# Centring two groups at once in layer 0's normalisation, as four 64x64 tiles, with one group's column parities exchanged

### What does this kernel compute?

```python
x = x + _L0_conv_ref(_gn(x), ...)      # _gn: mean and variance per pair of channels
x = x + _L1_conv_ref(_gn(x), ...)

def _L0_conv_ref(z, ...):
    zn = _ln(z, ln_in_w, ln_in_b)      # over the 64 channels of each position
    a = m * sigmoid(zn @ w_ag + b_ag) * (zn @ w_ap + b_ap)
    b = m * sigmoid(zn @ w_bg + b_bg) * (zn @ w_bp + b_bp)
    p = einsum('bikc,bjkc->bijc', a, b)
    g = sigmoid(zn @ w_g + b_g)
    return (_ln(p, ...) @ w_z + b_z) * g
```

### What was edited?

Centring is done at every even step for two positions of the order, `n` and `n + 1`. Each is two 64x64 f32 tiles of 512 columns: a group whose unit is not split keeps its parities, and a group whose unit is split has its even-column channels written to partitions 64 to 127 and its odd-column channels to 0 to 63. The order of the groups becomes 0, 2, 1, 3, 4, 6, 5, 7 and so on, so that each pair has one group of either kind and together they use all four quarters of the array. The wait for a free bank becomes `sq_ready` of `n - 1` for the pair, where it was `n - 2` for one group. The exchanged group stays exchanged until the projections and the output gate, which write to the other bank of their pair; groups 0 and 1 of the gate are projected by parity instead of whole.

```diff
@@ -330,6 +330,20 @@
 
             return PS[:, 1 + n % 3, :]
 
+        def group_of(n):
+
+            return n ^ 3 if n % 4 in (1, 2) else n
+
+        def crossed(g):
+
+            return int(g // 2 % 2 in SPLIT_ROWS[0])
+
+        assert all(split_rows(0, u) == crossed(2 * u) for u in range(UB))
+
+        def group_rows(g):
+
+            return XT[:, g * GR:(g + 1) * GR, :].rearrange("p r n -> p (r n)")
+
         def spread_banks(n):
 
             return PS[:, 4 + n % 2 * 2:6 + n % 2 * 2, 0:2 * P]
@@ -599,11 +613,14 @@
             round_of = [t for t in range(NT) for _ in range(ROUNDS[t])]
             spreads = [entry for entry in SPREADS if entry[1] < NT - 1]
             for step in range(max(NG + SUMS_LAG, spreads[-1][0] + 1)):
-                if step < NG:
+                if step < NG and step % 2 == 0:
                     n = step
-                    reached(pe, sq_ready, n - 2)
-                    mm(cs_bank(n), cs, XT[:, n * GR:(n + 1) * GR, :].rearrange("p r n -> p (r n)")
-                       ).then_inc(mm1_done, 1)
+                    reached(pe, sq_ready, n - 1)
+                    for m in range(n, n + 2):
+                        for q in range(2):
+                            rows, to = (slice(h * CH, (h + 1) * CH) for h in (q, q ^ crossed(group_of(m))))
+                            last = mm(cs_bank(m)[to, :], cs[rows, rows], group_rows(group_of(m))[rows, :])
+                    last.then_inc(mm1_done, 2)
                 n = step - SUMS_LAG
                 if 0 <= n < NG:
                     square_sums(round_of[n], n - FIRST[round_of[n]])
@@ -658,7 +675,8 @@
                                 ends = r == 0 and i == 0, r == PR - 1 and i == 2
                                 for t in range(2):
                                     half_rows = slice(t * CH, (t + 1) * CH)
-                                    last = mm(PS[:, 2 * s + t, r * QW:(r + 1) * QW], x[half_rows, :],
+                                    bank = 2 * s + (t ^ crossed(g) if layer == 0 else t)
+                                    last = mm(PS[:, bank, r * QW:(r + 1) * QW], x[half_rows, :],
                                               w[half_rows, (2 * q + t) * QW:(2 * q + t + 1) * QW],
                                               ends[0] and not begun, ends[1] and (layer == 0 or begun))
                             else:
@@ -670,17 +688,18 @@
                         last.then_inc(proj_done[layer], 1)
 
                 def project_gate(g):
-                    if layer == 0 and g < AHEAD:
+                    if g < AHEAD and not crossed(g):
                         for r in range(GR):
                             last = rows_times(PS[:, g, :], g, r, E_G)
                         last.then_inc(g_done, 1)
-                    elif layer == 0:
+                    else:
+                        at = g % 2 * GR * CH if g < AHEAD else 0
                         for r in range(GR):
                             hi, lo = (half(g, i)[:, r * P:(r + 1) * P] for i in range(2))
                             for i, (x, w) in enumerate(((hi, w_hi), (hi, w_lo), (lo, w_hi))):
                                 for q in range(2):
                                     rows = slice(q * CH, (q + 1) * CH)
-                                    last = mm(PS[:, q, r * CH:(r + 1) * CH], x[rows, :],
+                                    last = mm(PS[:, q ^ crossed(g), at + r * CH:at + (r + 1) * CH], x[rows, :],
                                               w[rows, E_G + q * CH:E_G + (q + 1) * CH], i == 0, i == 2)
                         last.then_inc(g_done, 1)
 
@@ -905,7 +924,7 @@
 
             for n in range(NG):
                 act.wait_ge(mm1_done, n + 1)
-                nc.scalar.activation(XT[:, n * GR:(n + 1) * GR, :].rearrange("p r n -> p (r n)"), cs_bank(n),
+                nc.scalar.activation(group_rows(group_of(n)), cs_bank(n),
                                      ACT.Identity, bias=T[:, 15:16], scale=CF[:, C_NE0:C_NE0 + 1]
                                      ).then_inc(zc_done, 1)
 
@@ -925,7 +944,7 @@
             for u in range(TL):
                 n = NG - TL + u
                 act.wait_ge(zn_done, n + 1)
-                nc.scalar.activation(half(n, 0), zn[:, n % 8], ACT.Copy).then_inc(hi_done, 1)
+                nc.scalar.activation(half(group_of(n), 0), zn[:, n % 8], ACT.Copy).then_inc(hi_done, 1)
 
             for layer in range(2):
                 base = NQ * NG * layer
@@ -1043,15 +1062,17 @@
                             reached(act, z_done, g - 1)
                             nc.scalar.activation(pt[:, k % 2], PS[:, 4 + k % 2, :], ACT.Copy).then_inc(pt_ready, 1)
                             ahead = isinstance(g, int) and g < AHEAD
-                            act.wait_ge(g_done, g + 1)
+                            whole = ahead and not crossed(g)
+                            at = g % 2 * GR * CH if ahead else 0
+                            act.wait_ge(g_done, g + (2 if ahead and crossed(g) and g % 2 == 0 else 1))
 
                             reached(act, xadd_done, g - 3)
-                            if ahead:
+                            if whole:
                                 nc.scalar.activation(sg[k % 4], PS[:, k, :], ACT.Sigmoid,
                                                      scale=T[:, 22:23]).then_inc(sg_done, 1)
                             else:
                                 nc.scalar.activation(sg[k % 4].rearrange("p (r q c) -> p r q c", r=GR, q=2),
-                                                     PS[:, 0:2, 0:GR * CH].rearrange("p q (r c) -> p r q c", r=GR),
+                                                     PS[:, 0:2, at:at + GR * CH].rearrange("p q (r c) -> p r q c", r=GR),
                                                      ACT.Sigmoid, scale=T[:, 22:23]).then_inc(sg_done, 1)
                         if lo[2] <= k < lo[3]:
                             h = g - 4
@@ -1076,7 +1097,8 @@
 
             def low(n):
                 pool.wait_ge(hi_done, n + 1)
-                nc.gpsimd.tensor_tensor(half(n, 1), zn[:, n % 8], half(n, 0), ALU.subtract).then_inc(lo_done, 1)
+                hi, lo = (half(group_of(n), i) for i in range(2))
+                nc.gpsimd.tensor_tensor(lo, zn[:, n % 8], hi, ALU.subtract).then_inc(lo_done, 1)
 
             for n in range(NG - TL):
                 low(n)
@@ -1325,10 +1347,10 @@
                         dve.wait_ge(lo_done, low_count(u - 8))
                 else:
                     reached(dve, lo_done, n - 7)
-                xt = two(XT[:, n * GR:(n + 1) * GR, :].rearrange("p r n -> p (r n)"))
+                xt = two(group_rows(group_of(n)))
                 V.tensor_tensor(two(zn[:, n % 8]), xt, spread_banks(n), ALU.mult).then_inc(zn_done, 1)
                 if not last:
-                    V.tensor_tensor(two(half(n, 0)), xt, spread_banks(n), ALU.mult).then_inc(hi_done, 1)
+                    V.tensor_tensor(two(half(group_of(n), 0)), xt, spread_banks(n), ALU.mult).then_inc(hi_done, 1)
                 elif u - 2 in LOWS_V:
                     low(u - 2)
 
@@ -1338,7 +1360,8 @@
 
                 n = NG - TL + u
                 dve.wait_ge(hi_done, n + 1)
-                V.tensor_tensor(half(n, 1), zn[:, n % 8], half(n, 0), ALU.subtract).then_inc(lo_done_v, 1)
+                hi, lo = (half(group_of(n), i) for i in range(2))
+                V.tensor_tensor(lo, zn[:, n % 8], hi, ALU.subtract).then_inc(lo_done_v, 1)
 
             for n in range(NG):
                 for t in range(NT):
```

### Where does the old version spend its time?

How to read it: one execution, slowest core, us unless ns; L and a number is a source line. 1 busy time by engine, 2 the same in 40 slices (tenths; PEclk the granted TensorE clock), 3 DMA queues, 4 the chain that set the end, 5 groups by cost and what they waited for, 6 DMA issues and landing times.

```text
span 1057.4 us, 40552 instructions
## 1 busy us (share of the span) xinstructions
PE 959.8 (91%) x16588; PEld 753.6 (71%) x16588; DVE 764.8 (72%) x1276; ACT 676.3 (64%) x1104; POOL 476.6 (45%) x416
## 2 busy tenths in 40 slices
PE   5679999599999999996999998699999999869997
PEld 5633444498899888995899997587878878745554
DVE  6836778866877868777999998764656646458886
ACT  5748777355666656555677775385766848547775
POOL 0002556674390843904787785291854909400000
PEclk9979999689999999998999998699999999989999
DMA  9900000001203112079999870004114050289995
GB/s 340 371 11 1 2 2 2 2 3 47 117 4 122 41 58 105 4 203 224 230 217 206 200 161 1 2 4 130 35 47 118 4 160 4 75 198 280 361 322 200
DMA packets 159903, 122.03 MB, mean 115 GB/s; under 512 B 70788, under 2 KB 136708, under 8 KB 157704
## 3 DMA queue, kind: packets, MB, share of 16 engines
q1 hardware_dynamic: 159752, 119.74, 39.8%
HBM read 69.38 MB, written 50.33 MB: 113 GB/s over the span
## 4 chain that ended last, share of the span: by engine, by line
PE 80%; DVE 7%; DMA 4%; issue 3%; ACT 3%; POOL 2%; SPq 1%; DVEq 0%; POOLq 0%; ACTq 0%
PE PS L508 69%; DMA AB<-x 3%; PE PS L803 3%; PE PS L818 3%; PE PS L850 2%; PE PS L595 2%; POOL AB L362 1%; PE PS L522 1%; DMA AB<-k_scratch 1%; DVE XT_ALL L1498 1%; SPq L376 1%; ACT WK L948 1%; DVE AB L1329 1%; DVE WK L1366 0%; DVE WK L1374 0%
## 5 line engine op out<-in xcount | busy, mean ns | idle before, releaser
L508 PE MATMUL PS<-EFF,XT_ALL 64*128 64x64 f16 (+1 forms) x11088 | 327.0, 199 | 8.8 <-POOL XT_ALL L1079 3.2
L508 PEld LDWEIGHTS PS<-EFF,XT_ALL 64*128 64x128 f16 (+1 forms) x11088 | 297.5, 97 | 51.4 <-issue 26.3
L508 PE MATMUL PS<-AB 64*128 64x128 bf16 (+2 forms) x2058 | 237.7, 284 | 22.3 <-POOL AB L1143 7.7
L508 PEld LDWEIGHTS PS<-AB 64*128 64x128 bf16 (+2 forms) x2058 | 198.7, 122 | 61.4 <-DVE XT_ALL L1331 14.2
L948 ACT ACTIVATE WK<-PS,T 128x512 f32<-128x512 f32 x256 | 174.5, 685 | 96.4 <-PE PS L508 84.8
L1143 POOL TENSOR_TENSOR AB<-WK,AB 128x512 f32 x128 | 145.3, 1163 | 111.4 <-ACT AB L958 110.5
L362 POOL TENSOR_TENSOR AB<-WK,MS 128x512 f32 x96 | 130.6, 1392 | 106.1 <-DVE WK L1366 106.0
L1079 POOL TENSOR_TENSOR XT_ALL<-AB,XT_ALL 128x512 f16<-128x512 f32 x60 | 71.0, 1187 | 140.8 <-DVE XT_ALL L1331 136.0
L1374 DVE TENSOR_TENSOR WK<-PS,WK 128x512 f32<-128x512 f32 x128 | 85.8, 686 | 32.2 <-ACT WK L948 32.2
L1366 DVE TENSOR_TENSOR WK<-PS,WK 128x512 f32<-128x512 f32 x128 | 86.7, 688 | 30.7 <-ACT WK L948 25.1
L1390 DVE BATCH_NORM_STATS2 REC<-WK 128x512 f32 x64 | 44.4, 694 | 58.7 <-ACT WK L977 58.7
(11 more groups left out here) (200 smaller groups left out, 1467.3 us busy)
## 6 DMA issues: line engine op xcount, KB each, us to landing
AB<-x SPq DMA_DIRECT2D x64, 512.0 KB, 7.0
p_scratch<-WK SPq DMA_DIRECT2D x32, 512.0 KB, 2.6
k_scratch<-WK SPq DMA_DIRECT2D x128, 128.0 KB, 1.9
AB<-k_scratch SPq DMA_DIRECT2D x32, 512.0 KB, 11.5
out<-AB SPq DMA_DIRECT2D x16, 1024.0 KB, 8.1
AB<-p_scratch SPq DMA_DIRECT2D x29, 512.0 KB, 8.0
AB<-p_scratch SPq DMA_DIRECT2D x2, 640.0 KB, 5.8
AB<-spread SPq DMA_DIRECT2D x1, 896.0 KB
```

What stands on the lines that cost most here:

```text
L508: return nc.tensor.matmul(dst, lhsT, rhs, start=start, stop=stop)
```

### How long did it take before?

| | before |
|---|---|
| median of 3 runs | 1055.02 us (1051.19 to 1056.0) |
| profiled execution: own time, span | 1059.29 us, 1057.4 us |
| TensorE busy over the span | 959.8 us (91%) |
| VectorE, ScalarE, GpSimd busy | 764.8 (72%), 676.3 (64%), 476.6 (45%) us |
| chain that ended last, by engine | PE 80%, DVE 7%, DMA 4%, issue 3%, ACT 3% |
| 130 to 150 us: PE, DVE, ACT, POOL busy | 19.80, 16.40, 15.41, 11.51 us, granted clock 1.00 |
| 190 to 210 us: PE, DVE, ACT, POOL busy | 12.26, 16.06, 7.58, 13.08 us, granted clock 0.67 |

### What was expected?

The prediction took TensorE to bound the stage at 1.86 us a step. About 19 us of VectorE's waits plus some 4 us from earlier spreading, less a few kept, gave 18 us off: 1037 us, within 1030 to 1045.

### What happened to the run time?

Run time went down by 1.5%.

The changed kernel takes 1039.38 us, the median of four runs (1037.58 to 1043.32); the kernel before takes 1055.51 us beside it (1051.19 to 1056.47). The ratio is 0.985, with a 95% interval of 0.9829 to 0.9872, so the change is worth about 16 us.

What follows compares the result with a forecast made beforehand.

Steps and rivals of the forecast that it cites:

- another stage of the same kernel: Layer 1's output: four f32 tiles take 1.12 us for two groups, so centring a group should cost about 0.56 us.
- three engines would be level: Normalisation stage: TensorE and ScalarE near 1.36 us a step, VectorE near 1.5 us, so not all 38 us is gained.
- VectorE's waits set the ceiling: Normalisation stage: VectorE's waits for TensorE, 23.5 us in all, limit the gain to about 23 us, earlier start included.
- its row work would take some of it: Each round: TensorE blocked behind VectorE's 3.7 us row work, and waiting in pairs, keep a few of 23 us.
- 19 us of VectorE's waits ahead of the last row work: Before the last round's row work: about 19 us of VectorE's waits for TensorE count towards the ceiling.
- 4 us for an earlier start of the spreading: Start of the stage: the first spreading starts earlier, adding some 4 us to the ceiling.
- kept back 5 us for stops: Normalisation stage: pair waits and TensorE blocked behind row work keep a few of 23 us, leaving 18 us gained.
- a falling clock would take the gain back: Normalisation stage: TensorE's granted clock halves, over 1.8 us a step, projections delayed, about 1060 us; chance of slower 0.03.
- the gate's changed tiles cost nothing visible: Output gate: its changed tiles are few and add no visible time.

### Why was the prediction right?

The prediction was 1037 us, within 1030 to 1045, and the kernel takes 1039.38 us: 16 us less where 18 were forecast.

*Why the kernel became faster.* The main cause of the measured outcome is that the four 64x64 f32 tiles of a pair of groups run in four different quarters of TensorE's array at the same time, in the part of layer 0's normalisation that TensorE bounded. Centring one group took 1.06 us of the 1.86 us that TensorE spent on each group; now two groups take 1.02 us, and a group 1.31 us in all. With the parity exchange taken away, so that the same tiles of the same pairs shared two quarters, the centring of a pair took 1.93 us instead of 1.09 us, the stage 99.1 us between first and last row work (99.5 before, 84.2 changed), and the kernel 1060.5 us, with no gain left. The Trainium skill, "TensorEngine Tiling (Array Packing)", section Tiling Modes, says that tiles work independently of one another; both traces agree, 1.09 us for eight records over four quarters and 1.93 us over two. The prediction had the size of it from another stage of the same kernel, four f32 tiles of one shape for two groups in 1.12 us, and that carried over (1.02 us from its start to the next instruction's).

*That not all of it is gained, since three engines would be level.* This was right, and the engines' paces too. The prediction gave TensorE 1.36 us a step, ScalarE the same and VectorE 1.2 us and its row works. Measured were 1.31 us a step, a step being one group, with TensorE without a gap and ScalarE without a wait. With ScalarE's squaring halved a pair stayed at 2.61 us; with TensorE's spreading cut to two parts of three it came to 2.57 us, and the kernel to 1039.5 us; with both it came to 2.39 us, and the kernel to 1034.7 us. Relieving either engine alone gave back 0.05 us of a pair at most. The Trainium skill, "TensorEngine Tiling (Array Packing)", section Performance Considerations, says that tiling speeds up TensorE but not the copying out of PSUM, which may become the bottleneck after a fourfold speedup. The trace agrees in part: with the centring at twice its speed, ScalarE's reading is level with TensorE while groups are both centred and spread.

*That VectorE's waits set the ceiling and its row work would take some of it.* Right in kind. The row work is what VectorE does once for each round of groups, before TensorE can spread the round's deviations. VectorE's waits for TensorE from the first row work to the last fell from 24.3 to 8.9 us, and the stretch from 99.5 to 84.2 us. With three operations taken out of each row work, 0.98 us of VectorE, the kernel before kept its two middle rounds at 25.77 us (25.77 and 25.78 us without the edit), while the round of the changed kernel that ran at a granted clock of 1.00 in both runs went from 21.90 to 20.92 us; the whole changed kernel lost 5.2 us. So the row work moved from slack onto the path: VectorE holds up the spreading, which stands in front of the next centring in TensorE's order. A stop of TensorE before the spreading was 1.93 us long behind one row work. With these stops the last three rounds took 1.56 to 1.68 us a group, more than the 1.5 us that the prediction gave VectorE with its row works.

*The terms that were mis-sized.* The prediction took 19 us of VectorE's waits ahead of the last row work, added 4 us for an earlier start of the spreading, and kept back 5 us for stops. The 19 us count only the waits from 100 us on (19.9 us); from the first row work on they were 24.3 us, and 8.9 us of them stayed. So the ceiling was some 5 us too low and what was kept back some 4 us too small, and that 19 less 5 comes close to the measured 15.2 us is in part luck.

The 4 us of the start were too many. In the two profiles the first spreading comes 33.4 us after the first centring before the change and 29.9 us after it, 3.5 us earlier, but much of that is the clock. The kernel before had a granted clock of 0.50 from 72 to 78 us in its profile. With only its row work shortened, which cannot act before the first row work, it had 1.00 there, and its first spreading came after 30.1 us. The changed kernel with only its spreading cut to two parts, which cannot act before the first spreading, had 1.00 there too, and took 28.4 us: 1.7 us less. Up to the first row work these two need 24.1 and 23.3 us, 0.8 us apart, at mean clocks of 0.93 and 0.85. With the 15.2 us behind it that makes 16.0 us, an estimate that agrees with the 16 us of the medians. The trace of the changed kernel shows what holds the start: there is no spreading yet, and TensorE waits for ScalarE's squares.

```profile
81.85 1.09 PE L522 MATMUL PS<-XT_ALL,AB 64*64 64x512 f32 x8 [0.90 <-ACT AB L932]
...
84.42 1.09 PE L522 MATMUL PS<-XT_ALL,AB 64*64 64x512 f32 x8 [0.89 <-ACT AB L932]
```

A pair takes 2.57 us there, 1.29 us a group, where the kernel before at the full clock needs 1.41 us. The two windows of the kernel before, without and with the shorter row work:

```profile
72.00:78.00 6.00, 6.00 (x22) 1.52 (x21) 1.86 (x6) 2.71 (x4) 0.00 (x0) 0.50 0.19 46
```

```profile
72.00:78.00 6.00, 6.00 (x46) 2.27 (x44) 1.96 (x7) 5.30 (x8) 0.00 (x0) 1.00 0.14 46
```

These are the windows from 72 to 78 us, of the kernel before and then of that kernel with the shorter row work (length, busy us and count of TensorE's matmuls, its weight loads, VectorE, ScalarE and GpSimd, then the granted clock, the DMA share and GB/s). TensorE is busy throughout in both, with 22 matmuls in the first and 46 in the second. The prediction gave no working for its 4 us. How often the start runs at the lower clock was not measured.

*That a falling clock would take the gain back.* The forecast of slower, at about 1060 us, rested on this, with 3 in 100. Over the stage, from the first row work to the last, the granted clock was 0.98 in the changed kernel, and the stage kept its gain. A small part of it came: see the last section.

*That the gate's changed tiles cost nothing visible.* No run tests this alone. From the start of the projections to the end the changed kernel took 842.2 us and the kernel before 845.1 us in their profiles, so no cost is seen.

### What carries over to other kernels?

When a matrix has its content in diagonal blocks, half of the array multiplies zeros; pair two tiles of work and exchange the halves of one, and the time of both is that of one, if whatever reads the exchanged one can take the halves apart anyway. Before counting on the whole gain, set the paces of the other engines beside the new one, waits removed: here ScalarE was level with it at once, and VectorE's serial work, slack before, came onto the path. Look for the same tile shape elsewhere in the trace to size such a change, and compare the clock of several executions before taking the start of one as typical.

### What did the runs show of the hardware that was not expected?

TensorE's clock fell in the middle of the shortened stage. After the row work of 148.66 us TensorE had stood idle 2.06 us and then 0.42 and 0.28 us, and the next pair took 1.85 us instead of 1.09. The timeline's row and the windows of 156 to 158 us and of 158.4 to 160 us, of the changed kernel:

```profile
156.60 1.85 PE L522 MATMUL PS<-XT_ALL,AB 64*64 64x512 f32 x8
```

```profile
156.00:158.00 2.00, 2.00 (x20) 0.70 (x16) 2.00 (x4) 0.00 (x0) 1.96 (x2) 0.50 0.00 0
158.40:160.00 1.60, 1.60 (x48) 0.99 (x44) 0.71 (x2) 1.47 (x3) 1.02 (x1) 1.00 0.03 10
```

The granted clock is at the lower of its two levels (0.50, 1.2 GHz) and then back at 2.4 GHz. The kernel before kept 1.00 from 110 to 170 us, where TensorE was busy for 58.5 of 60 us. Here the pair took 0.76 us longer, and VectorE, busy until then, waited 1.11 us for TensorE behind it. With ScalarE and TensorE both relieved another pair took 1.93 us, at 110.77 us, with a granted clock of 0.55 from 110.7 to 112.7 us, behind a stop of 2.16 us. So this stage, in which TensorE now stops at each row work, gives a little of its gain back.
